# A relu that writes back into PSUM, and a high/low split that reads it there

## The edit

In the main loop the relu writes its output over its input in the PSUM pair. The cast and the subtraction read the pair. The relu's wait for the subtraction of the group before, which kept `h_full` from being overwritten, is gone. TensorE's transposes into a pair wait until the first layer's subtraction has read it, where they waited for its relu. The stage for the edges keeps its `h_full`.

```diff
                 for k in range(K):
                     act.wait_ge(l_ps[n], g * K + k + 1)
-                    after(act, hlo_ok[n], g)
-                    nc.scalar.activation(h_full[:, n, k], ps[:, k], ACT.Relu, bias=bias[:, n, k:k + 1]).then_inc(hf_ok[n], 1)
+                    nc.scalar.activation(ps[:, k], ps[:, k], ACT.Relu, bias=bias[:, n, k:k + 1]).then_inc(hf_ok[n], 1)
                 act.wait_ge(hf_ok[n], (g + 1) * K)
-                nc.scalar.copy(h_hi[:, h], h_full[:, n]).then_inc(hhi_ok[n], 1)
+                nc.scalar.copy(h_hi[:, h], ps[:, :, :]).then_inc(hhi_ok[n], 1)
...
-            def low_h(g, n, h):
+            def low_h(g, n, h, ps):
                 dve.wait_ge(hhi_ok[n], g + 1)
-                nc.vector.tensor_tensor(h_lo[:, h], h_full[:, n], h_hi[:, h].bitcast(f32), ALU.subtract).then_inc(hlo_ok[n], 1)
+                nc.vector.tensor_tensor(h_lo[:, h], ps[:, :, :], h_hi[:, h].bitcast(f32), ALU.subtract).then_inc(hlo_ok[n], 1)
...
-                        low_h(g + 1, 0, (u + 1) % 2)
+                        low_h(g + 1, 0, (u + 1) % 2, pair[(u + 1) % 4])
...
-                    low_h(g, 1, 2)
+                    low_h(g, 1, 2, pair[u])
...
                     if not (last and u >= 2):
-                        pe.wait_ge(hf_ok[0], (g + 1) * K)
+                        pe.wait_ge(hlo_ok[0], g + 1)
                         turn_rows(i + (u + 2) // U, (u + 2) % U, pair[u])
```

More of the change, by code:

```diff
@@ L658, in _ @@
             dve.wait_ge(cleared, 7)
-            low_h(0, 0, 0)
+            low_h(0, 0, 0, pair[0])
             dve.wait_ge(b_in, 96)
```

## What the kernel has to compute

```python
def _sage_conv(x, src, dst, W_l, b_l, W_r):
    msgs = x[src]
    agg = segment_sum(msgs, dst, num_segments=100000)
    deg = segment_sum(ones(25000), dst, num_segments=100000)
    mean = agg / maximum(deg, 1.0)[:, None]
    return mean @ W_l + b_l + x @ W_r

h = relu(_sage_conv(x, src, dst, W1_l, b1, W1_r))
h = relu(_sage_conv(h, src, dst, W2_l, b2, W2_r))
x = layernorm(x + h @ W3 + b3)
```

## Baseline

| what | value |
|---|---|
| time, median of 3 runs (range) | 2995.66 us (2994.37 to 2997.53) |
| profiled execution, span | 2989.1 us |
| TensorE matmul busy | 2869.4 us (96%) |
| VectorE busy | 2445.0 us (82%) |
| GpSimd busy | 2151.1 us (72%) |
| ScalarE busy | 1997.4 us (67%) |
| main loop, 1000 to 1500 us: TensorE / VectorE / ScalarE busy | 495.52 / 404.65 / 349.82 us |
| granted TensorE clock there, share of full | 1.00 |

### Its profile

One profiled execution on the slowest core, in us unless ns is written; L12 is line 12 of the kernel. 1 busy time (PEld: TensorE's weight loads), 2 busy tenths in 40 slices (PEclk: granted clock), 3 DMA queues, 4 the chain that ended last, 5 costly groups with the idle time before them and its releaser, 6 DMA issues. The chain is left out here.

```text
span 2989.1 us, 55620 instructions
## 1 busy us (share of the span) xinstructions
PE 2869.4 (96%) x18457; PEld 2581.4 (86%) x18457; DVE 2445.0 (82%) x4001; ACT 1997.4 (67%) x2992; POOL 2151.1 (72%) x1732
## 2 busy tenths in 40 slices
PE   5999999999999999999999999999999989999996
PEld 4888989898888889898988888898989879888885
DVE  5787887879787878878787878788787879899896
ACT  3676766767676767667676767676676746555554
POOL 5777777777776767667777767677777747777776
PEclk9999999999999999999999999999999999999998
DMA  4444444444444445444444444444444366666663
GB/s 131 151 152 145 162 150 149 154 142 161 152 155 148 153 143 165 149 148 154 143 159 154 155 147 153 145 164 149 148 154 145 130 205 232 235 223 226 238 221 141
DMA packets 253121, 488.25 MB, mean 163 GB/s; under 512 B 37615, under 2 KB 165206, under 8 KB 253090
## 3 DMA queue, kind: packets, MB, share of 16 engines
q1 hardware_dynamic: 202498, 387.58, 38.6%
q0 software_dynamic: 50176, 99.91, 10.3%
q10 hardware_dynamic: 416, 0.40, 0.0%
HBM read 284.67 MB, written 206.22 MB: 164 GB/s over the span
## 5 line engine op out<-in xcount | busy, mean ns | idle before, releaser
L487 ACT ACTIVATE h_full<-pair,bias 128x512 f32<-128x512 f32 x784 | 531.6, 685 | 681.2 <-PE pair L861 666.4
L649 DVE TENSOR_TENSOR h_lo<-h_full,h_hi 128x1024 fp32r<-128x1024 f32 x392 | 651.7, 1663 | 188.3 <-ACT h_hi L489 188.2
L391 POOL TENSOR_TENSOR xb<-xn,b_row 128x1024 f32<-128x1024 f32 x196 | 471.5, 2405 | 297.7 <-DVE y L671 295.9
L345 POOL DMA_INDIRECT xe<-in_x_dram,e_stage x392 | 500.9, 1278 | 176.9 <-issue 97.7
L872 PE MATMUL pair<-w_hi,h_hi 128*128 128x256 f32 x1960 | 565.4, 288 | 26.6 <-DVE h_lo L649 24.5
L872 PE MATMUL pair<-w_lo,h_hi 128*128 128x256 f32 x1960 | 555.3, 283 | 0.0
L872 PE MATMUL pair<-w_hi,h_lo 128*128 128x256 f32 x1960 | 555.2, 283 | 0.0
L489 ACT CAST h_hi<-h_full 128x1024 fp32r<-128x1024 f32 x392 | 412.0, 1051 | 12.5
L872 PEld LDWEIGHTS pair<-w_hi,h_hi 128*128 128x128 f32 x1960 | 375.6, 192 | 51.7 <-DVE h_lo L649 47.7
L500 ACT ACTIVATE o<-y,nb,rs 128x256 f32<-128x256 f32 x784 | 407.2, 592 | 5.6 <-DVE nb L702 5.3
L861 PE MATMUL pair<-xt_hi,w_hi 128*128 128x512 f32 x980 | 401.6, 410 | 7.9 <-DVE xt_lo L645 4.3
(11 more groups left out here) (124 smaller groups left out, 6439.6 us busy)
## 6 DMA issues: line engine op xcount, KB each, us to landing
xn<-in_x_dram SPq DMA_DIRECT2D x196, 512.0 KB, 4.0
out_dram<-o SPq DMA_DIRECT2D x196, 512.0 KB, 2.6
seg<-seg_tab SPq DMA_DIRECT2D x74, 512.0 KB, 5.1
xdb_tab<-xdb SPq DMA_DIRECT2D x49, 512.0 KB, 4.8
h_tab<-src_h SPq DMA_DIRECT2D x49, 512.0 KB
h_tab<-dst_h SPq DMA_DIRECT2D x49, 512.0 KB, 6.3
xn<-h_tab SPq DMA_DIRECT2D x49, 512.0 KB, 5.1
xb<-xdb_tab SPq DMA_DIRECT2D x49, 512.0 KB, 4.1
```

What stands on the lines that cost most here:

```text
L345: nc.gpsimd.indirect_dma_start(out=xe[:, kind, s], out_offset=None, in_=x, in_offset=bass.IndirectOffsetOnAxis(ap=e_stage[:, kind, s:s + 1 ...
L391: nc.gpsimd.tensor_tensor(xb[:, b], xn[:, u], b3_row[:, :].unsqueeze(1).to_broadcast([P, S, D]), ALU.add).then_inc(xb_ok, 1)
L487: nc.scalar.activation(h_full[:, n, k], ps[:, k], ACT.Relu, bias=bias[:, n, k:k + 1]).then_inc(hf_ok[n], 1)
L649: nc.vector.tensor_tensor(h_lo[:, h], h_full[:, n], h_hi[:, h].bitcast(f32), ALU.subtract).then_inc(hlo_ok[n], 1)
```

## Expected

The prediction took TensorE, about 99% busy in the main loop, as the bound. Its one term was 90% of the weight loads' 47.4 us wait: 2995.7 - 43 = 2953 us, range 2938 to 2976.

## Measured

The kernel now needs 1.6% less time.

The changed kernel takes 2946.39 us (median of 4 runs, 2944.49 to 2950.26) against 2996.18 us before (4 runs): a ratio of 0.9838, interval 0.9824 to 0.9852. That is 49.8 us less, against a forecast saving of 43 us. The profiled executions span 2946.3 and 2989.1 us, 42.8 us apart; each is a single execution.

The account below looks back on a forecast made before the run.

Parts of the forecast that it names:

- TensorE bounds the loop, so only its gaps can be given back: Main loop: TensorE is busy about 99% of each stretch at clock 1.00; savings on other engines give back only its gaps.
- The subtraction falls to 1.21 us, 0.46 us less, 175 us for 382 of them: VectorE's L649 in the loop: operand in PSUM makes each 1.21 us, saving about 175 us, nearly all off the path.
- 90% of the weight loads' wait comes back, 43 us: Third layer: TensorE's weight loads stood 47.4 us idle until h_lo was ready; 90% of that, 43 us, is saved.
- Which measure of the gap: Third layer's wait: weight loads' 47.4 us preferred to matmuls' 24.5 us, since a matmul's modelled end hides part of a gap.
- The pair held longer costs nothing, as 3 us are spare: TensorE's transposes into the pair: they wait for the subtraction, which ends at 1305.07; they begin at 1308.04, so 3 us spare.
- ScalarE's relu into PSUM costs at most 0.1 us: ScalarE's relu, now writing PSUM: same bytes, no row for it; its 685 ns expected to change by less than 0.1 us.
- The dropped wait of the relu: ScalarE's relu in the main loop: the wait that it loses was said to have cost nothing visible.
- The way to a slower kernel: PSUM traffic slows the relu or TensorE's writes by 1% of 2450 us, losing 24 us: about 3010 us; chance slower 0.07.

## Looking back

### Why the prediction was right

The main cause is settled. In the kernel before, VectorE's second-layer subtraction read two SBUF tiles and issued while GpSimd's 2.4 us addition was running on SBUF tiles. It stood until the addition was over, and TensorE, which sets the pace of the loop, stood 47.4 us at the third layer's weight loads for its result, 43.9 us of them behind subtractions that had been held in this way. With that one operand in PSUM alone (relu and cast left in SBUF) the kernel took 2945.3 us against 2991.93; with everything else of the change but that operand it took 2992.59 us.

- **TensorE bounds the loop, so only its gaps can be given back.** Right. VectorE's subtractions lost 174.8 us of busy time (651.7 to 476.9 us, all 392 of them) and the kernel 49.8 us. The rest was slack: between 100 and 2550 us 147 subtractions were held, and behind 95 of them TensorE waited. The forecast called nearly all of VectorE's saving off the path, which does not go with its own 43 us of 175. Measured, 28% of it was on the path.
- **The subtraction falls to 1.21 us, 0.46 us less, 175 us for 382 of them.** Right: 1216 ns on average, none above 1225 between 100 and 2550 us. (The means that it had read, 1683 and 1212 ns, give 0.47 us and 180 us. Those 382 subtractions lost 168.3 us, as the stretch that was read had a few more long ones than the rest.) The forecast put the length down to the addition beside it, and the run with that addition cut to 458 ns shows it: 2950.03 us with all operands still in SBUF.
- **90% of the weight loads' wait comes back, 43 us.** Right in mechanism, somewhat small in size. The wait fell by 43.9 us, 93%. The time fell by 49.8 us (44 to 53 us: the interval 0.9852 to 0.9824 taken on 2996.18), and by 46.6 us in the run with the operand alone. The last addition of the loop began 46.4 us sooner (at 2346.4 after 2392.8 us) while the first began within 0.4 us of the same time, so the loop gave back slightly more than the full 43.9 us. The mis-sized step is the cut to 90%, made for waits that might stay, a share that no row gave: only the last stayed, 3.5 us at the end of the loop, where no subtraction had been held. The stage behind the loop adds scatter of its own: from the loop's last subtraction to the end of the span it took 580.6 us before and 584.3 after, and 579.9 to 586.9 in the other four traced kernels, none of which changes it. So the two traced executions lie only 42.8 us apart, the loop's 46.4 less 3.7. What makes up the few us between the 43.9 us of recorded waits and the 46.6 and 49.8 us of the medians was not isolated; the single runs of one kernel lie as far apart, 6 us after and 3 and 8 us in the two sets before.
- **Which measure of the gap.** The matmuls' own wait for the same tile was 24.5 us and would have promised half of the gain. The choice of the weight loads' was right.
- **The pair held longer costs nothing, as 3 us are spare.** Right: no wait of the transposes for the subtraction appears, and the run with only the second layer's subtraction moved, which leaves TensorE's old wait in place, took 2946.4 us, the same as the full change.
- **ScalarE's relu into PSUM costs at most 0.1 us.** Right, and it came out shorter: 660 ns after 684, and the cast reading PSUM 1014 after 1051. Neither is worth time here, since the full change and the subtraction's operand moved alone differ by 1 us (2946.39 and 2945.3). The dropped wait of the relu for the old subtraction is worth nothing either: it was still there in the run with the operand alone.
- **The way to a slower kernel**, PSUM traffic slowing TensorE's writes by 1%, did not happen: between 1200 and 1600 us five of the six groups of 512-column matmuls took 391 to 393 ns before and 390 to 392 after, and the sixth 413 and 412, at a granted clock of 1.00.

### What to carry to other kernels

When the same VectorE instruction takes 1.2 us in one place and 1.8 or 2.6 in another, subtract the end of the GpSimd instruction beside it from its own end: a constant remainder a little below its unblocked length (1.08 to 1.10 us against 1.21 here) means that it was blocked. Both remedies tried here, an operand in PSUM and a shorter partner, gave all of the time back; the subtraction's own work stayed the same. Then ask which of the blocked instructions the bounding engine waits for: moving one of two subtractions gave all of the gain here. Where TensorE bounds the kernel, size the gain by the waits of its weight loads, since the matmuls' own waits showed only half of it here (24.5 of 47.4 us).

### What the runs showed that was not expected

- Which subtraction is held goes by layer: between 100 and 2550 us all 147 long ones belong to the second layer and none to the first (at 44.9 us, before the loop has settled, one of the first layer takes 2.62 us). GpSimd's addition waits for the residual (L671 before) or, when gathers keep GpSimd busy until then, follows them; half of 190 additions stood idle for the residual. The second layer's subtraction comes two VectorE steps behind that residual (at 1311.52 after an end at 1309.68), while the 2.41 us addition that began at 1309.83 still runs. The first layer's subtraction comes 3 to 5 us later, when the addition is over.
- The order is a matter of tenths of a microsecond. Of the 45 second-layer subtractions that were not held, 43 issued 0.1 to 0.2 us after an addition had ended.
- GpSimd was held by VectorE as well: its 4-column copy for the gathers (L342) took 1195 ns before and 180 ns after, and the gathers (L345) 1259 and 1031 ns, 1200 to 1600 us. GpSimd's busy time fell from 2151.1 to 1855.1 us though the change touches none of its instructions.
- A relu that writes over its PSUM input is 24 ns shorter than one that writes SBUF (660 against 684 ns, 128x512), and no engine was seen to pay for it.
